# TensorE's products of zeros ahead of the context and ahead of the first turned queries are left out of a cross-attention and mixture-of-experts kernel

## What was changed

Both calls of `warm` do nothing.

```diff
-WARM = (7, 16)
+WARM = (0, 0)
```

## The program it belongs to

```python
# x (2, 1024, 256), ctx (2, 77, 256); H = 16, hd = 16
q = (ln(x) @ q_w.T + q_b)                  # heads; head-wise layernorm, rotary embedding, scale
k, v = (ctx @ kv_w.T + kv_b)               # heads; head-wise layernorm of k
o = softmax(q @ k.T) @ v
x = x + o @ out_w.T + out_b
g = softmax(ln(x) @ gate_w); top 2 of 8, renormalised
y_e = gelu(ln(x) @ w1[e] + b1[e]) @ w2[e] + b2[e]
out = x + sum over the top 2 of g_e * y_e
```

## The kernel as it stood

| | |
|---|---|
| time, median of 3 runs | 491.68 us (490.3 to 494.0) |
| profiled execution: its time, its span | 491.58 us, 489.8 us |
| mean granted TensorE clock | 0.977 |
| PE busy | 451.2 us (92%) |
| DVE busy | 214.9 us (44%) |
| ACT busy | 203.7 us (42%) |
| POOL busy | 172.6 us (35%) |
| chain that ended last | PE 54%, DVE 20%, DMA 15% |

### Profiler output for the unedited kernel

The page is one execution under the profiler, slowest core; times in us unless marked ns, Lnnn a source line. Parts: engine busy times, 40 slices in busy tenths (PEclk is TensorE's granted clock), DMA queues, the critical chain, the costliest instruction groups (busy, mean ns, idle before and its releaser), DMA issues.

```text
span 489.8 us, 10476 instructions
## 1 busy us (share of the span) xinstructions
PE 451.2 (92%) x3007; PEld 410.3 (84%) x3008; DVE 214.9 (44%) x795; ACT 203.7 (42%) x693; POOL 172.6 (35%) x186
## 2 busy tenths in 40 slices
PE   8679899999999859979989999999999999999993
PEld 7467788788788748879889999999999999999992
DVE  2777989999999722443411112111121121111211
ACT  2127775865875813533222322332332332332230
POOL 5611022342331442453633433433433433333122
PEclk9888999999999988989999999999999999999999
DMA  8302993302200544467866767667557657668411
GB/s 278 93 8 63 349 388 134 44 1 45 44 4 22 95 143 137 114 172 136 188 164 184 199 198 194 145 197 205 151 183 209 164 163 211 172 162 285 109 23 21
DMA packets 45324, 70.98 MB, mean 145 GB/s; under 512 B 12422, under 2 KB 33773, under 8 KB 45133
## 3 DMA queue, kind: packets, MB, share of 16 engines
q1 hardware_dynamic: 35877, 59.48, 40.3%
q0 software_dynamic: 8512, 10.26, 12.4%
q10 hardware_dynamic: 904, 0.87, 0.5%
HBM read 60.82 MB, written 10.80 MB: 146 GB/s over the span
## 4 chain that ended last, share of the span: by engine, by line
PE 54%; DVE 20%; DMA 15%; issue 4%; SPq 4%; POOL 2%; ACT 1%; DVEq 0%; POOLq 0%
PE bank L773 23%; PE bank L787 23%; DMA table<-slot_table 11%; DVE low L970 3%; DMA w1b<-in 2%; PE bank L609 2%; PE bank L633 1%; PE bank L713 1%; DVE xn L864 1%; DVE bst L853 1%; PE bank L562 1%; POOL krs L319 1%; PE bank L647 1%; SPq L265 1%; DMA xall<-in 1%
## 5 line engine op out<-in xcount | busy, mean ns | idle before, releaser
L531 ACT ACTIVATE hTs<-bank,b1s 128x128 f32<-128x128 f32 x312 | 89.0, 370 | 174.9 <-PE bank L773 174.8
L773 PEld LDWEIGHTS bank<-xgTs,w1b 128*128 128x128 f32 x1248 | 149.1, 196 | 11.3 <-issue 6.2
L773 PE MATMUL bank<-xgTs,w1b 128*128 128x128 f32 x1248 | 150.1, 280 | 8.4 <-DVE xgTs L1221 4.9
L787 PE MATMUL bank<-w2s,hTs 128*128 x624 | 141.2, 379 | 0.7 <-DVE yb L1229 0.7
L787 PEld LDWEIGHTS bank<-w2s,hTs 128*128 128x128 f32 x624 | 115.5, 190 | 15.2 <-issue 1.1
L392 POOL DMA_INDIRECT out<-ys,sidx x39 | 62.0, 1591 | 130.8 <-DVE gs L1237 120.9
L1229 DVE TENSOR_TENSOR yb<-bank,b2s 128x256 f32<-128x256 f32 x39 | 16.6, 425 | 121.2 <-PE bank L787 121.2
L476 ACT ACTIVATE probs<-bank,low 128x77 f32<-128x77 f32 x256 | 59.9, 346 | 4.3 <-DVE low L970 4.0
L1221 DVE COPY xgTs<-bank 128x256 f32<-128x256 f32 x39 | 16.5, 424 | 88.4 <-PE bank L713 88.4
L385 POOL DMA_INDIRECT xg<-xn_rows,gidx x39 | 39.3, 1008 | 32.2 <-POOL gidx L382 32.2
L609 PE MATMUL bank<-kz,qTs 128*128 128x308 f32 (+2 forms) x128 | 41.6, 435 | 3.7 <-ACT probs L476 3.0
(11 more groups left out here) (133 smaller groups left out, 402.0 us busy)
## 6 DMA issues: line engine op xcount, KB each, us to landing
w1b<-in SPq DMA_DIRECT2D x39, 1024.0 KB
w2s<-in SPq DMA_DIRECT2D x8, 1024.0 KB, 11.9
out<-xall SPq DMA_DIRECT2D x8, 256.0 KB, 4.7
xn_rows<-xn SPq DMA_DIRECT2D x8, 256.0 KB, 8.1
xall<-in SPq DMA_DIRECT2D x1, 1536.0 KB, 10.7
b2s<-in SPq DMA_DIRECT2D x1, 1024.0 KB, 11.3
w1b<-in ACTq DMA_DIRECT2D x3, 256.0 KB, 4.4
table<-slot_table SPq DMA_DIRECT2D x39, 1.0 KB
```

The costliest lines, as they stand in the source:

```text
L531: last = nc.scalar.activation(hTs[:, place, j, :], hT_banks[a][:, (j % 4) * P:(j % 4 + 1) * P], ACT.Gelu, bias=b1s[:, bass.ds(KF * e + j, 1)])
L773: last = mm(hT_banks[j // 4][:, (j % 4) * P:(j % 4 + 1) * P], w1b[:, place, k, j * P:(j + 1) * P], xgTs[:, k, :], start=k == 0, stop=k == ...
L787: last = mm(y_bank[:, 0:D], hTs[:, place, j, :], w2s[:, bass.ds(KF * e + j, 1), :].rearrange("p a d -> p (a d)"), start=j == 0, stop=j == ...
```

## Expected

The prediction took a chain of short dependent steps, not TensorE's throughput, as the bound; +2.2 us (lost clock less removed queue) and -1.2 us (avoided low clock) made +1.0 us from 491.68, so 492.7 us, range 490.0 to 496.0 us.

## Measured

Slower: a run takes 0.60% more time than it did.

The changed kernel took 494.3 us (median of 9, 491.78 to 496.41) against 491.22 us for the kernel before (median of 9 beside it). The ratio is 1.0060, with a 95% interval of 1.0031 to 1.0089. That is 2.9 us slower (the two medians lie 3.1 us apart), and the whole interval lies above 1.

A forecast was written before the change was run, and what follows sets the result against it.

The forecast's parts named there:

- The net +2.2 us: First turned queries to second query product: half clock delays the product 2.8 us, less 0.6 us of removed queue.
- 2.8 us later by the clock: Second pair's query product: ends about 2.8 us later if the half clock holds for some 4 us of work.
- 0.6 us earlier: Behind the keys: queries ready at 27.61 us wait 0.6 us for the zeros until 28.23 us; removal gives that back.
- some 4 us: Before 33.5 us: of about 5 us of TensorE work, some 4 us would run at half clock.
- the expected return of 1.2 us: At 38 to 40 us, where the kernel before ran at 0.50: delayed, denser work avoids part, about -1.2 us.
- the first seven bought nothing: Setup: the seven products end at 4.53 us, in idle time before 5.27 us; removing them frees and loses nothing.
- an earlier clock in other executions: Setup, on the way to the keys: the seven may lift the clock earlier elsewhere, worth up to 2 us.
- the first 10 us ran at half pace: Setup: despite a shown clock of 1.00, passes of 0.24 to 0.25 us mean half clock until about 10 us.

## Review

### Why the prediction was right on the verdict and short on the size

The forecast was 492.7 us, 1.0 us slower and within 1%; the kernel took 494.3 us, 1.0060 (1.0031 to 1.0089) of the time before. The direction and the verdict within 1% were right. The sum was too small by some 2 us: one term was six times too large, and one was left out of it.

**The main cause is the lost clock behind the keys.** The sixteen products of zeros ran from 21.99 to 28.23 us, the clock was at 0.50 when they began and rose to 1.00 at 27.15 us beneath them. Without them TensorE idled from 22.35 to 27.83 us and took up the first turned queries, the first scores and the start of the second query product at 1.2 GHz; the clock came back at 34.26 us. From the first product of the scores to the end of the query product that was 6.25 us instead of 4.15 us. The stretch from the last sum of the first queries to VectorE's read of the second query product grew from 6.62 to 8.83 us. In all four traces without the sixteen (or with four of them) it took 8.33 to 8.83 us, in all four with thirteen or sixteen 6.42 to 6.91 us. With the sixteen alone left out the kernel took 1.0059 of the time before (1.0023 to 1.0096), 2.9 us more.

**The net +2.2 us was right, its parts were not quite.** The prediction had the query product 2.8 us later by the clock and 0.6 us earlier because no zeros stand ahead of the ready queries. The net was measured as 2.21 us (8.83 less 6.62). Counted from the last sum of the first queries, their turning began 0.75 us later after the change and 1.15 us before, so 0.40 us came back. From there to the read of the query product it took 8.08 us instead of 5.47 us, 2.61 us more. The 2.8 us was a guess: it doesn't follow from the "some 4 us" of half clock named beside it, so that the net fits to a hundredth is luck in part. At full clock the earlier start would not have been worth even 0.40 us: with thirteen products, which end ahead of the queries, the stretch shortened by 0.20 us, as the scores then waited for the spread keys.

**The step that failed: the expected return of 1.2 us.** The kernel before has a second low stretch, 37.4 to 40.8 us, and the prediction took 1.2 us for the changed kernel's escape from part of it. In the profiled execution the clock did stay at 1.00 there, and it was worth 0.19 us: from the second query product's read to the first residual 24.84 us before, 24.65 us after. Nor does the escape follow from the change alone. In a second trace of the changed kernel the clock was low from 39.49 to 42.90 us (24.71 us for the same way), and with nine products ahead of the context and all sixteen behind the keys it was not (24.66 us). It was missing in three of the four traces with four products or none behind the keys and in one of the four with thirteen or sixteen. Over eight traces that way took 24.65 or 24.66 us in the four without a second low stretch, and 24.71 to 24.86 us in the four with one. The chain of waits of the kernel after shows why so little hangs on it. Columns: start, duration, what.

```profile
35.91 0.70 DVE qc L869
...
36.64 0.76 DVE qr L883 x2
37.40 0.59 DVE qrs L888
38.00 0.55 DVE low L970
...
40.11 0.70 DVE qc L898
...
41.93 0.70 DVE qr L902
...
43.76 0.70 DVE qr L922
...
44.48 0.70 DVE qr L925
```

From 35.9 to 45 us the second pair's queries are made on VectorE, step upon step. In the kernel before, the chain of the same place ran through TensorE at half clock for 2.85 us:

```profile
37.71 1.30 PE bank L621 x5
39.00 1.55 PE bank L609 x2
...
40.58 0.64 DVE low L970
```

Yet these slow passes ran beside the same work of VectorE, a chain nearly as long, and pushed it back by only 0.2 us. The prediction gave no working for its 1.2 us; a low clock is worth only what the next step then waits longer for TensorE.

**The step that held for one execution only: the first seven bought nothing.** Their end at 4.53 us does lie ahead of the first real work, which waited for a transfer:

```profile
5.27 0.78 PE L578 MATMUL bank<-early,w1b 77*128 77x77 f32 x4 [0.74 <-DMA early<-in]
```

In the profiled execution they bought little: the first real passes took 0.25 us each with the seven and without them, and VectorE read the keys' product at 12.51 and 12.67 us. Over several executions it looks otherwise. With the same seven products the clock first rose at 4.19, 5.07, 9.33 and 10.08 us in four traces, and the keys' product was read at 10.32, 10.78, 12.04 and 12.51 us. Without them it rose at 8.77, 10.36 and 11.07 us and the read came at 11.85, 12.67 and 12.87 us. The means are 11.4 and 12.5 us, so about 1 us, but from four and three traces that overlap. With the seven alone left out the kernel took 1.0041 of the time before (1.0006 to 1.0076), 2.0 us more, and the interval comes close to nothing. The prediction named an earlier clock in other executions as worth up to 2 us, and gave it no place in the sum. The Trainium skill, page "TensorE: Matmul & The Clock Gate", section "What's actually happening", says that the number of products which one kernel runs at the low clock differs from run to run; these traces agree, with rises from 4.19 to 10.08 us behind identical work.

**The sum as measured.** +2.2 us (first stretch), -0.2 us (second low stretch, where it is escaped), about +1 us (an estimate for the seven, from the two means): +3.0 us, against 2.9 us by the ratio, whose interval is 1.5 to 4.4 us. The fit is no closer than that.

**Reading the clock at the start.** That the first 10 us ran at half pace while the view showed 1.00 was read rightly from the passes (eight took 2.00 us, and 1.10 us where the clock had risen before them). With nine products ahead of the context the pace changed between 6.84 and 7.01 us, together with the start of the clock's record at 6.95 us. The same page of the Trainium skill, section "Seeing it yourself", warns not to trust single clock events fully and to check them against the cost. The trace agrees: the 1.00 shown ahead of the record's first rise stands beside passes of 0.25 us.

**What stays open.** The two profiled executions differ by 4.0 us at the end, 2.18 us of it in place at the first residual. Another 1.45 us came at 105 us, where VectorE idled for 1.37 us ahead of a product that had been ready since 104.3 us, and the profile names no known releaser. Waits of the kernel after, 101 to 108 us:

```profile
DVE qc L869 <- remote: 1.4, 1, 1.4
```

The third and the fourth residual lay 18.66 us apart before, 20.11 us after, 19.61 us in the changed kernel's second trace and 19.42 us with the sixteen left out alone, but 18.67 us with four products in their place. So VectorE idled there in all three traces with nothing behind the turned keys and in none of the other five. Whether that belongs to the change, and what VectorE waited for, the traces don't say.

It did not last: at the first result of the expert blocks (first L1229) the two executions lay 1.85 us apart, 199.16 and 201.01 us. The other 2.16 us of the 4.0 us arose between there and 258 us, where the clock was low for 3.4 us before and for 10.2 us after; that this is the cause isn't shown. From the first residual to the last result the eight traces took 424.7 to 427.6 us, and the longest was that with nine and sixteen products, whose median isn't slower. So the end of a single trace doesn't tell what the change is worth. Nor is it settled whether the two losses add: 2.0 us (the seven) and 2.9 us (the sixteen) when left out alone, 2.9 us together in both measurements of the changed kernel, all with intervals of a microsecond or more to each side.

### What to carry to other kernels

Products of zeros are not free to remove just because TensorE idles there: look at the granted clock when the next dependent work starts, and at whether the next step waits for TensorE. Here sixteen that ended 0.6 us after the queries were ready cost 0.2 us against thirteen and saved over 2 us; four that ended too early saved nothing. Price a low clock only by what the next step then waits longer, and where the rise of the clock moves between executions, take several traces before calling a warm-up useless.

### What the runs showed of the hardware that was not expected

- The first rise of the clock moved by 6 us (4.19 to 10.08 us) between executions with the same seven products ahead, and carried VectorE's read of the keys' product with it by 2.2 us (10.32 to 12.51 us).
- The profile's granted clock is 1.00 ahead of the first recorded rise although passes ran at half pace: eight passes of L567 took 2.00 us at "1.00", and 1.10 us in a trace whose record had begun before them, at 4.19 us.
- Transposes slow down with the clock as products do: four of 128x128 took 0.60 to 0.66 us at 1.00 and 1.06 to 1.12 us at 0.50.
- The second low stretch (3.4 us, somewhere between 34.9 and 42.9 us) came in four of eight traces, in one of the two of the changed kernel. The way beside it took 24.71 to 24.86 us with it and 24.65 or 24.66 us without.
